# Zeros written by GpSimd between the last twenty gathers of a recommendation tower

**Profiler page.** One profiled execution on the slowest core, in us unless ns is written; L12 is line 12 of the kernel. 1 busy time (PEld: TensorE's weight loads), 2 busy tenths in 40 slices (PEclk: granted clock), 3 DMA queues, 4 the chain that ended last, 5 costly groups with the idle time before them and its releaser, 6 DMA issues.

```text
span 163.8 us, 2551 instructions
## 1 busy us (share of the span) xinstructions
PE 116.1 (71%) x1012; PEld 94.1 (57%) x1012; DVE 71.1 (43%) x148; ACT 63.8 (39%) x109; POOL 68.0 (42%) x67
## 2 busy tenths in 40 slices
PE   0059899999859697044223119997899978898794
PEld 0046688887737484021112019986688777797682
DVE  3587979999966735021110003543002732144011
ACT  3193788997774713200001053453122341243110
POOL 2487778887877777777777200000000000000000
PEclk9999999999996999955555555898579997799579
DMA  2956745868868931211121100000000000000000
GB/s 62 376 200 223 214 149 216 250 215 215 266 199 288 248 90 48 67 49 48 48 64 48 32 0 0 4 4 0 0 4 0 0 4 0 0 4 4 0 0 1
DMA packets 8447, 14.90 MB, mean 91 GB/s; under 512 B 3524, under 2 KB 4036, under 8 KB 8436
## 3 DMA queue, kind: packets, MB, share of 16 engines
q1 hardware_dynamic: 6228, 10.28, 19.7%
q0 software_dynamic: 1920, 3.94, 8.8%
q10 hardware_dynamic: 288, 0.52, 0.9%
HBM read 14.74 MB, written 0.00 MB: 90 GB/s over the span
## 4 chain that ended last, share of the span: by engine, by line
PE 39%; POOL 21%; another core or an unknown queue 18%; issue 7%; DMA 7%; ACT 4%; DVE 3%; ACTq 0%
POOL X L187 21%; PE ps_g L244 11%; PE ps_l L284 11%; PE ps_i L256 4%; PE ps_l L301 4%; DMA X<-in_tbl,ids_all 4%; DMA ids_all<-in_ids 3%; PE ps_x L224 2%; PE ps_l L209 2%; PE ps_l L207 2%; ACT ET L530 2%; PE ps_i L268 2%; DVE early L428 1%; PE ps_l L314 1%
## 5 line engine op out<-in xcount | busy, mean ns | idle before, releaser
L187 POOL DMA_INDIRECT X<-in_tbl,ids_all x60 | 67.2, 1119 | 22.7 <-issue 18.0
L207 PE MATMUL ps_l<-onehot,high 128*128 128x512 f32 x96 | 43.1, 448 | 28.0 <-issue 13.7
L414 DVE TENSOR_SCALAR onehot<-ids_row,vocab 128x512 fp32r<-128x512 int32 x84 | 37.1, 494 | 24.6 <-remote 12.3
L209 PE MATMUL ps_l<-onehot,low 128*128 128x512 f32 x96 | 41.1, 428 | 0.0
L207 PEld LDWEIGHTS ps_l<-onehot,high 128*128 128x128 f32 x96 | 20.0, 209 | 36.2 <-issue 28.5
L244 PE MATMUL ps_g<-ET 128*58 128x52 f32 x512 | 18.2, 236 | 7.6 <-ACT ET L530 7.0
L244 PEld LDWEIGHTS ps_g<-ET 128*58 128x58 f32 x512 | 17.1, 153 | 9.4 <-ACT ET L530 7.4
L209 PEld LDWEIGHTS ps_l<-onehot,low 128*128 128x128 f32 x96 | 20.3, 211 | 3.8
L428 DVE COPY early<-ps_g 26x208 f32<-26x208 f32 x32 | 11.6, 364 | 24.2 <-PE ps_g L244 23.3
L284 PE MATMUL ps_l<-ZT,w 128*128 128x128 f32 (+3 forms) x72 | 17.7, 431 | 1.7 <-ACT ZT L548 1.7
L524 ACT ACTIVATE onehot<-distance 128x512 fp32r<-128x512 f16 x12 | 7.6, 632 | 28.9 <-remote 20.0
(11 more groups left out here) (25 smaller groups left out, 43.5 us busy)
## 6 DMA issues: line engine op xcount, KB each, us to landing
early<-in_tbl_look SPq DMA_DIRECT2D x12, 512.0 KB, 6.8
ids_row<-in_ids_look SPq DMA_DIRECT2D x10, 256.0 KB
X<-in_tbl,ids_all POOLq DMA_INDIRECT x60
ids_row<-in_ids_look ACTq DMA_DIRECT2D x2, 256.0 KB
w<-in_W_top SPq DMA_DIRECT2D x2, 256.0 KB
w<-in_W_top SPq DMA_DIRECT2D x1, 512.0 KB
w<-in_W_top SPq DMA_DIRECT2D x1, 222.0 KB
ids_all<-in_ids SPq DMA_DIRECT2D x1, 54.0 KB, 5.1
```

Of the source, the lines that this page charges most:

```text
L187: pool.indirect_dma_start(out=X[:, t % 2, at, :], out_offset=None, in_=tables[f][:, :], in_offset=bass.IndirectOffsetOnAxis(ap=ids_all[:, ...
L207: pe.matmul(ps_l[f % 2][:, 0:batch], high[:, f % HIGHS, c, :], onehot[:, at % ONEHOTS, :], start=(c == 0), stop=False)
L209: pe.matmul(ps_l[f % 2][:, 0:batch], low[:, f % RING, c, :], onehot[:, at % ONEHOTS, :], start=False, stop=(c == CHUNKS - 1)).then_inc(chu ...
L414: dve.tensor_scalar(onehot[:, at % ONEHOTS, :], ids_row[:, f % ROWS, :], vocab[:, c:c + 1], None, ALU.is_equal).then_inc(onehot_ready, 1)
```

**Old kernel.**

| what | value |
|---|---|
| time, median of 3 runs | 164.0 us (162.23 to 165.9) |
| profiled execution, its own time | 165.6 us |
| span of its profile | 163.8 us |
| mean granted TensorE clock, share of full | 0.833 |
| busy: TensorE matmul, VectorE, ScalarE, GpSimd | 116.1, 71.1, 63.8, 68.0 us |
| the 60 gathers | 67.2 us busy, 1119 ns each |

**Computes.**

```python
e = jnp.stack([tbl_0[ids[:, 0]], ..., tbl_26[ids[:, 26]]], axis=1)   # 512 x 27 x 128
xactions = jnp.einsum('bfd,bgd->bfg', e, e)
z = xactions[:, _TRIL_I, _TRIL_J]                                    # 512 x 351
h = jnp.concatenate([z, dense_ctx], axis=1)                          # 512 x 367
h = jnp.maximum(h @ W_top1 + b_top1, 0.0)                            # 512 wide
h = jnp.maximum(h @ W_top2 + b_top2, 0.0)                            # 256 wide
y = h @ W_top3
```

**Change tried.** From the fortieth gather on (counted from 0, so twenty of the sixty), GpSimd first writes zeros to a scratch of 128 partitions by 256 columns that nothing reads, and waits for that write before it issues the gather.

```diff
+SPACED = 40
+SPACE = 256
...
+        space = sb("space", [P, SPACE])
...
-        turned = sem("turned")
+        turned, spaced = sem("turned"), sem("spaced")
...
                     for f in group:
+                        if t * N_GATHER + at >= SPACED:
+                            pool.memset(space[:, :], 0.0).then_inc(spaced, 1)
+                            pool.wait_ge(spaced, t * N_GATHER + at - SPACED + 1)
                         pool.indirect_dma_start(
                             out=X[:, t % 2, at, :], out_offset=None, in_=tables[f][:, :],
```

**Effect.** Faster: a run takes 6.3% less time than it did.

The kernel with the zeros took 154.8 us, median (152.27 to 155.93), against 164.21 us before (162.23 to 165.9), four executions of each. Some executions of a kernel fall into a slower state; the faster ones alone stand at a ratio of 0.9365, 95% interval 0.916 to 0.957. The profiled execution took 155.93 us and its span is 154.1 us, 9.7 us less than the span before.

The account below looks back on a forecast made before the run. The kernel was taken as bound by signals, TensorE's increments held back by tight gathers. About 16 us from one-hots and 5 us before the first product, less 4 given back: 164 - 17 = 147 us, range 141 to 172.

Parts of the forecast that it names:

- the tight gathers hold TensorE's counts back: Before the first pair product: gathers of 0.94 us with 0.30 us between were taken to delay TensorE's increments.
- Each memset costs GpSimd 0.40 us, and the wait and next issue 0.30 us more, 14 us in all: On GpSimd, before the last 20 gathers: 20 x 0.70 = 14 us, with the last gather at about 104 us.
- That this lies off the path: GpSimd's added 14 us cost nothing, since the last gather's data is turned among the last pair products, long after.
- The five late one-hots take 2 us instead of 18.3 us: Look-up after 69.61 us: if pauses let increments through, five one-hots take 5 x 0.41 us, saving about 16 us.
- the way to the first product shrinks by 5 us more: From ScalarE's last one-hot to the first pair product: 9.7 us with a few matmuls and copies shrink by some 5 us.
- 4 us are given back as gathers run beside the products: In the pair products: of the 21 us won, 4 are lost because gathers now run beside them.
- Slower, 178 us, if counts stay late for as long as gathers are issued: Rival: spacing does not help, so the first product moves 14 us later; slower by over 2% had chance 0.26.

**Why the prediction was right, and which term was not.**

The main cause of the gain is that longer pauses between GpSimd's gathers let TensorE through. While gathers of 0.94 us follow each other with 0.30 us between, TensorE crawls: its counts of finished blocks reach VectorE up to about 9.5 us after the matmul's row, and even matmuls that wait for nothing start a few at a time with up to 2.5 us between. With about 0.60 us or more between the last twenty gathers, the look-up was through before they ended, the first pair product started at 91.94 us instead of 97.61 us, and the kernel took 154.8 us instead of 164.21 us. Four runs bear on the cause. Moving the twenty gathers behind the look-up, without any zeros, moved the crawl into the pair products, for no gain (166.6 us beside 165.5 us). Leaving the twenty out, with an output that is then wrong, took 144.0 us beside 163.0 us. Zeros in one column instead of 256, a gap of 0.38 us, gained nothing (164.5 us beside 165.5 us). And where GpSimd paused for 2.46 us without a write, 56 rows of matmuls went through in 3.17 us. That tight gathers hold TensorE back is shown by these runs. That the zeros help by the length of the pause alone, and not by the width of the write, is likely but was not shown with a pause ahead of every gather.

The idle time of 0.30 us alone does not bring the crawl. In the kernel before, sixteen gathers from 13.10 us on had 0.30 us between as well, but took 0.94 to 2.02 us each, 1.62 us from start to start on average, and VectorE's one-hots ran beside them in bursts. The last twenty came 1.26 us apart. So the pace of the gathers goes with the crawl, and a burst of VectorE goes with slower gathers; what starts a crawl was not tested.

Point by point:

- *The kernel is bound by signals around the change, and the tight gathers hold TensorE's counts back.* Right, but too narrow. Not the counts alone are held: raising the count only every second block left the kernel at 163.3 us beside 165.5 us, and pair products that wait for nothing crawl as well. The prediction said counts; the runs show all of TensorE's stream.
- *Each memset costs GpSimd 0.40 us, and the wait and next issue 0.30 us more, 14 us in all.* The 0.40 us held, the 0.30 us did not. The memsets took 0.39 us on average (0.33 us in most places), but the idle time did not grow; it fell from 0.30 to 0.27 us. From the first memset to the end of the last gather it took 33.0 us, against 24.9 us for the same twenty gathers before: 8.1 us, not 14. That this lies off the path held: the gathers end at 94.7 us, and the last is used among the last products.
- *The five late one-hots take 2 us instead of 18.3 us, the way to the first product shrinks by 5 us more, 21 us in all.* This is the term that was mis-sized: the first product moved by 5.7 us. The sum took the backlog at the fortieth gather from one execution, where only the twelfth and last feature was still to come. In the profile after, the gathers ahead of the fortieth ran tighter (the first memset starts at 61.69 us, where the corresponding gather of before started at 66.38 us), and the look-up was three features further back when the pauses began. The pauses then had four features to clear, not one. But 5.7 us compares two single executions: the kernel with zeros in one column, which gained nothing, reached its first product at 80.96 us in its own. The worth of the change is the 9.4 us between the medians.
- *Unforeseen, VectorE pays.* Beside the memsets a burst of seven one-hots takes 3.78 to 3.94 us, and 2.86 us without, about 1 us for each feature. The Trainium skill, "SBUF — State Buffer", section "SBUF: two separate sides", says that VectorE, in some of its modes, and GpSimd lock a shared pair of ports for a whole instruction, and the other waits. The trace agrees in that both suffer: some memsets beside such bursts took 0.49 us instead of 0.33 us. That this lock is the cause was not tested alone.
- *4 us are given back as gathers run beside the products.* Not with the change as it is: by the time the products start, two gathers are left. With zeros from the twentieth gather on, the products did start earlier (82.60 us) and gave all of it back (155.4 us).
- *Slower, 178 us, if counts stay late for as long as gathers are issued.* This did not happen, but in part it was near: a crawl that lasts with the gathers is what a pause of 0.38 us leaves, and a pause of 0.60 us only eases it.

Of the 9.7 us between the two spans, 2.2 us are the last first-layer block at a granted clock of 0.55 before and 1.00 after. Two kernels with no gain, the one with the gathers held and the one with one column, also ran it in 2.96 us, so this part does not belong to the change. The forecast counted 21 us ahead of the first product and 4 us lost behind it; the two traces show 5.7 us ahead of it and 4.0 us won behind it, 3.3 us of that in stretches with a higher granted clock, which the sum did not hold. That the total came out inside the range owes something to luck.

What stays open is what the gathers and TensorE share. Leaving gathers out removes GpSimd's work of issuing them and their DMA traffic together, and no run parted the two. The amount of traffic alone does not fit: in the kernel before, from 13.10 to 37.47 us, the DMA engines were 0.67 busy and moved 214 GB/s while TensorE was busy 23.27 of 24.37 us, and from 66.38 to 91.28 us, in the crawl, they were 0.20 busy and moved 53 GB/s. Whether recording the trace takes part in the crawl was not tested either.

**What to carry to other kernels.**

When several engines idle at once and wait for counts of work that the trace shows as long done, look for what runs without a gap at that time, even on an engine that is on nobody's path, and move it: if the stall moves along, it is the cause. A gain won in one stage counts only if the same disturbance does not meet the next stage; here three kernels whose traces had the first product 9 to 26 us earlier than the kernel that they were made from won nothing over it. Before sizing a backlog from one trace, or crediting a change with a shift between two traces, ask how much it may differ in another execution: at the fortieth gather the look-up stood in its ninth feature in one trace, in its twelfth in another, and in a third all its one-hots were made.

**What the runs showed of the hardware.**

- Beside gathers of 128 rows at a period of 1.25 us (0.94 us busy, 0.30 us idle), TensorE's pair-product matmuls (rows of the trace) started mostly one to four at a time, at intervals near 0.7, 1.4, 2.1 and 2.8 us, after a first burst of 32 to 57 without a break. Without gathers 160 such rows took 5.02 us.
- Gathers with the same 0.30 us between did not hold the look-up back where VectorE ran bursts of seven one-hots beside them: there gathers took up to 2.02 us, and 1.62 us from start to start on average.
- After a pause of 3.48 us without a write, the rest of the look-up and 34 rows of pair products went through beside gathers with 0.30 us between, for 9 us.
- The pause needed is short and its effect steep: 0.38 us between gathers gave 164.5 us (165.5 us with 0.30), 0.60 us in most places gave 154.8 us (164.2 us with 0.30).
- GpSimd's memset took 0.113 us for 1 column and 0.328 us for 256 columns (medians, 128 partitions, fp32).
- Sixteen waits on a semaphore that has long been reached cost GpSimd no time between gathers in seventeen of twenty places: the gap stayed at 0.30 us.
